# One third of a weight split: low part from TensorE and ScalarE instead of VectorE

### What is the reference?

```
x = x + layernorm(attention(layernorm(x)))      # 16 batches of 256 tokens, width 256, 2 heads
x = x + layernorm(moe(layernorm(x)))            # 8 experts, top 2, hidden width 688
moe:  logits = xf @ router_w.T;  probs = softmax(top2)
      g, u = xf @ gate_w.T, xf @ up_w.T         # float32 weights
      out = combine * ((silu(g) * u) @ down_w.T)
```

### What does the change do?

For the last third of each chunk the low part no longer comes from VectorE. Two steps after its split TensorE forms the remainder anew in a fifth bank: whole weight minus high part minus middle part. ScalarE copies that to the low part one step later. VectorE keeps the subtractions of the first two thirds; that of the second third moves one step back and waits for the repeated split, since it writes over the whole weights of the last third. The four banks are freed accordingly: that of a last third by its middle copy, the others by VectorE's subtraction.

```diff
+        def low_parts(u):
+            return u // 3 * 2 + u % 3 + 1
...
 # ScalarE, each step
+                    unit = split_unit(i, p, 3)
+                    if unit is not None and unit[2] == AGAIN:
+                        u, c, k, at, w = unit
+                        act.wait_ge(s_again, c + 1)
+                        act.activation(gu_w[:, c * PARTS + 2, at:at + w], ps_again[:, 0:w], ACT.Copy
+                                       ).then_inc(s_lo_again, 1)
...
 # TensorE, each step, behind attention_part and split_part
+            def split_again(i, p):
+                unit = split_unit(i, p, 2)
+                if unit is None or unit[2] != AGAIN:
+                    return
+                u, c, k, at, w = unit
+                pe.wait_ge(s_mid, u + 1)
+                wait(pe, s_lo_again, c)
+                ps = ps_again[:, 0:w]
+                pe.matmul(ps, identf[:, :], whole[:, c, at:at + w], start=True, stop=False)
+                pe.matmul(ps, minus_ident[:, :], gu_w[:, c * PARTS, at:at + w], start=False, stop=False)
+                pe.matmul(ps, minus_ident[:, :], gu_w[:, c * PARTS + 1, at:at + w], start=False, stop=True
+                          ).then_inc(s_again, 1)
...
 # split_part
-                wait(pe, s_lo, u + 1 - SPLIT_BANKS)
+                freed = u - SPLIT_BANKS
+                if freed >= 0 and freed % 3 == AGAIN:
+                    pe.wait_ge(s_mid, freed + 1)
+                elif freed >= 0:
+                    pe.wait_ge(s_lo, low_parts(freed))
...
 # VectorE, each step
-                    unit = split_unit(i, p, 2)
-                    if unit is not None:
+                    for step, third in ((2, 0), (3, 1)):
+                        unit = split_unit(i, p, step)
+                        if unit is None or unit[2] != third:
+                            continue
                         u, c, k, at, w = unit
-                        dve.wait_ge(s_remainder, min(u + 2, 3 * c + 3))
+                        if third == 0:
+                            dve.wait_ge(s_remainder, u + 2)
+                        else:
+                            dve.wait_ge(s_again, c + 1)
                         dve.wait_ge(s_mid, u + 1)
                         dve.tensor_tensor(gu_w[:, c * PARTS + 2, at:at + w], ps_split[u % SPLIT_BANKS][:, 0:w],
                                           gu_w[:, c * PARTS + 1, at:at + w], ALU.subtract).then_inc(s_lo, 1)
```

More of the change, by code:

```diff
@@ L48 @@
 SPLIT_BANKS = 4
+AGAIN = 2
+SPLIT_LOW = SPLIT_UNITS - WEIGHT_CHUNKS
 assert SPLIT_FIRST + SPLIT_UNITS + 2 <= 12 * FIRST_ROUND
@@ L220, in build @@
         ps_split = [bank[n][:, :] for n in range(SPLIT_BANKS)]
+        ps_again = bank[SPLIT_BANKS][:, :]
         ps_hT = bank[3][:, 0:2 * P]
@@ L267, in build @@
         s_remainder, s_mid, s_lo = sem("s_remainder"), sem("s_mid"), sem("s_lo")
+        s_again, s_lo_again = sem("s_again"), sem("s_lo_again")
         s_down = [sem("s_down0"), sem("s_down1")]
@@ L394, in round_ @@
                 if isinstance(i, int) and i == FIRST_ROUND:
-                    sp.wait_ge(s_lo, SPLIT_UNITS)
+                    sp.wait_ge(s_lo, SPLIT_LOW)
+                    sp.wait_ge(s_lo_again, WEIGHT_CHUNKS)
                 if has(i, 2):
@@ L931, in round_ @@
                 if isinstance(m, int) and m == 0:
-                    pe.wait_ge(s_lo, SPLIT_UNITS)
+                    pe.wait_ge(s_lo, SPLIT_LOW)
+                    pe.wait_ge(s_lo_again, WEIGHT_CHUNKS)
                     pe.wait_ge(s_sel, 2)
@@ L938, in round_ @@
                         split_part(i, p)
+                        split_again(i, p)
                         continue
```

### What does the profiler show before the change?

How to read it: one execution, slowest core, us unless ns; L and a number is a source line. 1 busy time by engine, 2 the same in 40 slices (tenths; PEclk the granted TensorE clock), 3 DMA queues, 4 the chain that set the end, 5 groups by cost and what they waited for, 6 DMA issues and landing times.

```text
span 739.5 us, 16161 instructions
## 1 busy us (share of the span) xinstructions
PE 654.5 (89%) x3692; PEld 424.7 (57%) x3693; DVE 453.4 (61%) x1825; ACT 360.9 (49%) x1024; POOL 249.4 (34%) x442
## 2 busy tenths in 40 slices
PE   2878764599999999999999999999879999999594
PEld 1444332367666676666767676676546666666241
DVE  3599888787777878787787876755511111111056
ACT  3666454364564646556454655645423333333134
POOL 5032331342424434243443424334441111111145
PEclk9999886599999999999999999999999999999797
DMA  7987110235444444534444354444533444447484
GB/s 219 309 257 218 48 37 7 79 123 164 118 151 149 153 142 133 165 126 144 142 146 150 124 161 137 142 153 137 170 133 113 149 126 138 140 159 254 161 351 181
DMA packets 73742, 112.94 MB, mean 153 GB/s; under 512 B 39117, under 2 KB 52943, under 8 KB 73696
## 3 DMA queue, kind: packets, MB, share of 16 engines
q1 hardware_dynamic: 63600, 82.23, 34.8%
q0 software_dynamic: 10096, 30.17, 12.8%
HBM read 93.80 MB, written 20.46 MB: 155 GB/s over the span
## 4 chain that ended last, share of the span: by engine, by line
PE 69%; DVE 11%; ACT 7%; issue 5%; DMA 4%; POOL 3%; SPq 1%; DVEq 0%; ACTq 0%; POOLq 0%
PE bank L758 29%; PE bank L781 22%; PE bank L768 6%; PE bank L968 3%; PE bank L814 2%; DVE gu_w L1249 2%; ACT L631 2%; DMA gu_w<-in_gate_up_dram 2%; ACT work L681 1%; PE bank L895 1%; ACT gated_hidden L631 1%; POOL dispatched L558 1%; DMA gu_w<-expert_out 1%; POOL dispatched L528 1%; PE bank L911 1%
## 5 line engine op out<-in xcount | busy, mean ns | idle before, releaser
L758 PE MATMUL bank<-gu_w,xT_buf 128*128 x1278 | 285.3, 359 | 10.1 <-DMA xT_buf<-dispatched 9.7
L781 PE MATMUL bank<-down_w,hT 128*128 128x256 f32 (+2 forms) x852 | 223.7, 385 | 4.2 <-issue 2.4
L1174 DVE TENSOR_TENSOR gated_hidden<-gated_hidden,bank 128x230 f32<-128x230 f32 (+1 forms) x213 | 83.5, 392 | 192.2 <-ACT gated_hidden L631 177.1
L631 ACT ACTIVATE gated_hidden<-bank 128x230 f32<-128x230 f32 (+1 forms) x213 | 77.4, 363 | 249.4 <-PE bank L758 245.7
L758 PEld LDWEIGHTS bank<-gu_w,xT_buf 128*128 128x128 bf16 x1278 | 124.4, 97 | 125.4 <-issue 13.1
L781 PEld LDWEIGHTS bank<-down_w,hT 128*128 128x128 f32 (+2 forms) x852 | 145.6, 191 | 19.5 <-issue 5.5
L518 POOL TENSOR_TENSOR pace<-half 128x1 bf16<-128x1 bf16 x103 | 22.7, 221 | 231.1 <-ACT y_buf L646 220.3
L768 PE MATMUL bank<-identf,gated_hidden 128*128 128x128 f32 (+2 forms) x426 | 81.9, 274 | 5.4 <-DVE gated_hidden L1174 5.4
L768 PEld LDWEIGHTS bank<-identf,gated_hidden 128*128 128x128 f32 (+2 forms) x426 | 56.6, 135 | 40.4 <-DVE gated_hidden L1174 10.2
L549 POOL DMA_INDIRECT expert_out<-y_buf,meta x71 | 71.7, 1009 | 14.1 <-POOL pace L518 6.6
L540 POOL TENSOR_TENSOR ln_var<-ln_mv,eps 128x2 bf16<-128x2 bf16 x48 | 9.1, 190 | 186.2 <-DVE ln_mv L1000 186.2
(11 more groups left out here) (161 smaller groups left out, 793.6 us busy)
## 6 DMA issues: line engine op xcount, KB each, us to landing
down_w<-in_down_dram SPq DMA_DIRECT2D x71, 768.0 KB, 4.3
gu_w<-in_gate_up_dram POOLq DMA_DIRECT2D x8, 1376.0 KB, 11.6
gu_w<-expert_out SPq DMA_DIRECT2D x14, 512.0 KB, 10.1
gu_w<-in_gate_up_dram POOLq DMA_DIRECT2D x8, 688.0 KB, 14.8
work<-in_base_dram SPq DMA_DIRECT2D x32, 128.0 KB, 3.7
out_dram<-gu_w SPq DMA_DIRECT2D x7, 512.0 KB, 2.6
xT_buf<-dispatched SPq DMA_TRANSPOSE x142, 2.3
residual<-work SPq DMA_DIRECT2D x16, 128.0 KB, 2.2
```

Of the source, the lines that this page charges most:

```text
L631: act.activation(gated[:, k, 0:w], ps_gu[k][:, 0:w], ACT.Silu).then_inc(s_gated, 1)
L758: last = pe.matmul(ps_gu[k][:, 0:w], xT_buf[:, n, q // PARTS, :], gu_w[:, bass.ds(first + q, 1), THIRD_AT[k]:THIRD_AT[k] + w] .rearrange(" ...
L781: last = pe.matmul(ps_out, hT[0:size, k, q, :], down_w[0:size, n % 2, at:at + DIM], start=(k == 0 and q == 0), stop=(k == 2 and q == 1))
L1174: dve.tensor_tensor(hidden[:, k, 0:w], gated[:, k, 0:w], ps_gu[k][:, w:2 * w], ALU.mult).then_inc(s_h, 1)
```

### What were the times without the change?

| what | value |
|---|---|
| median of three runs (lowest to highest) | 740.9 us (740.12 to 744.52) |
| profiled execution, its own time | 741.28 us |
| its span in the profile | 739.5 us |
| busy: TensorE, VectorE, ScalarE, GpSimd | 654.5, 453.4, 360.9, 249.4 us |
| VectorE low-part subtractions (L1249) | 48, 629 ns each, 30.0 us |
| ScalarE middle-part copies (L710) | 48, 550 ns each, 25.4 us |

### What did the forecast say?

A to-and-fro chain between VectorE and TensorE was taken to bound rounds 1 to 4. Five or so us of new waits less 2.5 us removed gave +2.5 us per round, +10 us over four: 751 us, range 736 to 762.

### Did it help?

New time over old: 1.0211, so slower.

The changed kernel takes 757.97 us (median of four runs, 754.10 to 760.29) against 741.52 us for the kernel before on the same chip: ratio 1.0211, 95% interval 1.0157 to 1.0265. It is 16 us slower.

A forecast was written before the change was run, and what follows sets the result against it.

The forecast's parts named there:

- Main cause: Rounds 1 to 4: VectorE's subtraction waits for transposes, split and repetition, TensorE's next split for its bank, closing a loop.
- +2.5 us per round: Rounds 1 to 4: five or so us of new waits less 2.5 us of removed work; +10 us over four rounds.
- step 7: Behind the softmax: the subtraction waits until about 108 (fast rate) or 110 (slow); 2 to 4 us of VectorE idling.
- step 10: Later in the same round: the same wait of VectorE's subtraction comes again, estimated at some 2 to 3 us.
- five or so: New waits per round in us, in steps 7 and 10; other VectorE work covers most of those in steps 1 and 4.
- the wrong subtraction: Step 7: the subtraction that ran at 106.28 was said to wait now for transposes, split and repetition.
- What was removed: Rounds 1 to 4: 16 VectorE subtractions of 0.63 us, 2.5 us per round or 10 us if all on the chain.
- nothing later absorbs the loss: After the split rounds: the +10 us stays in full, since TensorE bounds the expert rounds.
- strongest case for a faster kernel: Busier TensorE stays fast behind the softmax, repetitions fit its idle time: about 732 us; faster by over 1% given 0.2.

### Why was the prediction right in its direction and its main cause, and short by 7 us?

The prediction was 751 us (736 to 762); measured were 757.97 us against 741.52 before, 16 us slower.

**Main cause, as predicted.** TensorE's repeated split stood behind the attention part and the split of its step, VectorE's subtraction of the second third had to wait for it, and TensorE's next split waited for that subtraction to free a bank. VectorE sat idle for 27.3 us at this one wait, and TensorE for 10.3 us at the bank, where before the change the subtractions had cost them 9.4 and 6.0 us of waiting. With the repetition moved to the front of its step, and the work of all engines unchanged, the round fell from 29.2 to 24.9 us, VectorE's wait to 11.6 us, and the time from 757.97 to 748.44 us. The expert rounds then started 0.7 us earlier than before the change, where the change itself started them 10.5 us later. So the place of the repetition cost 11.2 us of profiled time (9.5 us by the medians); the extra work itself, put where TensorE idled, was made up for by VectorE's relief.

**The size in the split rounds, close.** The prediction's +2.5 us per round, +10 us over four rounds, was measured as +10.5 us at the start of the expert rounds. In round 4 VectorE waited 3.06 us in step 7 and 3.23 us in step 10, where 2 to 4 and 2 to 3 us were forecast; over all rounds its waits ahead of these subtractions grew by 17.9 us, 4.5 us a round, where five or so were forecast. The prediction named the wrong subtraction as the one that waits: that at 106.28 us in the trace before is the last third's and goes; the second third's, which had run at 104.62 us, takes its step. The path is the same, so the sum was not hurt. What was removed was in the main on the chain: with only the last third's subtraction replaced by a fill of 0.25 us (0.38 us less for each of 16, 6.1 us in all), the kernel took 736.74 us, 4.6 us less than before the change. And the matmuls by themselves, in the same place with nobody waiting for them, cost 4.9 us, not 16.

**The step that failed: the sum ended with the split rounds.** The prediction said that nothing later absorbs the loss, and took the later rounds as unchanged. The expert rounds, whose code is the same, lost another 4.2 us: VectorE stalled for 3.32, 2.91 and 3.18 us at the head of its loop, where it had idled 0.2 us before. The change had made VectorE's program shorter ahead of that loop, by 16 subtractions and their waits. With 16 tiny copies, each with two waits, put in, the stalls were gone, the instruction queue moved 26 packets as before the change instead of 41, and the rounds took 32.1 us again. The late start is not the cause: with the repetition moved to the front the start was no longer late, and the stalls stayed (3.39, 3.16 and 3.11 us). The Trainium skill, page "Runtime: NRT & Kernel Launch", section "Instruction fetch mechanics", says that instructions come in blocks and that a taken branch to a block outside the current two has to fetch it before execution goes on. The trace agrees with the 15 additional packets and the three stalls; which blocks the loop touches is not seen here.

**A second term that was missing, still open.** 4.3 us more came between the last softmax and the end: TensorE waited 5.94 instead of 4.29 us for a tile at the head of the last loop, and ran its next group of six matmuls in 2.51 instead of 1.33 us, the lower of its two rates (granted clock 0.50 instead of 1.00). All four profiled kernels with the changed split lost 2.8 to 4.3 us there. In each of them TensorE waited 0.9 to 1.2 us for a tile already in the round before, and GpSimd's last scatters, which the later tile follows, began 1.5 to 2.2 us later behind the last softmax than before the change; the kernels without the changed split had no such wait. Why that first tile came late no run shows.

**The other side.** The forecast's strongest case for a faster kernel was a busier TensorE that keeps its rate behind the softmax. In the first two rounds with splits it did: the granted clock was 1.00, against 0.92 and 0.93 before the change, and the rounds were still 3.3 and 1.9 us longer. With the repetition moved to the front they were 1.8 and 1.9 us shorter again, at the same granted clock of 1.00, so the order of the work cost time at the full rate too. Later the granted clock of a round rose only from 0.87 to 0.94, and the repetition in step 7 ran at the lower rate (2.3 us against about 1.2 in step 10). With the repetition first the granted clock of a round was 1.00, and the round 24.9 us, 1.7 us shorter than before the change. Even so, with the loop's stalls padded away too, the kernel took 744.29 us, ratio 1.0036 (1.0012 to 1.0060), so the change won nothing in any form tried: what it gained between rounds 3 and 5 (3.1 us) was set off by 1.9 us lost up to round 3 and 2.8 us lost at the end.

### What carries over to other kernels?

Work that is moved to an engine with room is paid for by where it stands in that engine's program: what others wait for belongs ahead of what waits itself, into the idle time that is already there. When a result is taken from a later step, follow who waits for the buffers that it frees, since a wait without slack on both sides becomes a loop. And after any change to unrolled code ahead of a loop, look at the idle time at the loop's head and at the packets of the instruction queue before blaming the change itself.

### What did the runs show of the hardware?

A loop whose own code was unchanged cost up to 3.4 us at each of three returns to its head, only because 16 subtractions and their waits were missing ahead of it; with as many instructions put back the idle time there was 0.2 us. Of 9.4 us of stalls the rounds lost 4.2. With the repetition first, TensorE was busy for 22.2 of a round's 24.9 us, without a pause above 1.5 us, and its granted clock was 1.00; before the change a pause of 4.1 us ahead of the softmax's transposes had left splits of 2.0 us in place of 1.04, and the round at 0.87. A round later, busy for 14.8 of 24.7 us with no pause above 1.8 us, the kernel with the repetition first was granted 0.88.
